# A routed attention and expert kernel: a new start on TensorE, the first expert pair moved among the last batches, and the last table in nine parts

**Trace summary.** How to read it: one execution, slowest core, us unless ns; L and a number is a source line. 1 busy time by engine, 2 the same in 40 slices (tenths; PEclk the granted TensorE clock), 3 DMA queues, 4 the chain that set the end, 5 groups by cost and what they waited for, 6 DMA issues and landing times.

```text
span 242.7 us, 6067 instructions
## 1 busy us (share of the span) xinstructions
PE 218.1 (90%) x1783; PEld 204.3 (84%) x1783; DVE 169.9 (70%) x737; ACT 147.5 (61%) x359; POOL 154.1 (63%) x196
## 2 busy tenths in 40 slices
PE   0797999999999999969998999999999999999800
PEld 0586999999999999959988999999999999999700
DVE  4869888879789987545998666676666676655500
ACT  2346989979999899875544544555544555534300
POOL 7713877787878777766677655566555566576430
PEclk9999999999999999999999999999999999999985
DMA  5999982423242447995997756645653566675200
GB/s 150 286 297 348 299 290 102 157 102 146 102 153 105 158 164 237 384 356 199 297 299 214 209 148 197 192 124 170 172 158 107 170 166 176 184 172 172 84 0 0
DMA packets 33855, 45.19 MB, mean 186 GB/s; under 512 B 3980, under 2 KB 27792, under 8 KB 33825
## 3 DMA queue, kind: packets, MB, share of 16 engines
q1 hardware_dynamic: 26736, 27.82, 40.9%
q0 software_dynamic: 6368, 16.85, 19.4%
q10 hardware_dynamic: 720, 0.14, 0.3%
HBM read 24.39 MB, written 20.86 MB: 186 GB/s over the span
## 4 chain that ended last, share of the span: by engine, by line
PE 74%; DVE 8%; DMA 5%; issue 3%; POOL 2%; ACT 2%; ACTq 1%; POOLq 1%; SPq 0%; DVEq 0%
PE bank L1004 19%; PE bank L883 7%; PE bank L892 6%; PE bank L898 5%; PE bank L986 5%; PE bank L988 5%; PE bank L987 5%; PE bank L906 4%; PE bank L897 3%; PE bank L918 3%; PE bank L875 3%; PE bank L919 3%; PE bank L920 3%; PE bank L967 3%; DMA bg_sb<-in_L_ffn_bg_dram 2%
## 5 line engine op out<-in xcount | busy, mean ns | idle before, releaser
L423 POOL DMA_INDIRECT out_dram<-rows x71 | 69.2, 974 | 45.2 <-DVE rows L794 32.0
L411 POOL DMA_INDIRECT sorted_rows<-rows,place x64 | 63.6, 994 | 19.9 <-issue 17.6
L1004 PE MATMUL bank<-w_sb,hidden 128*128 x568 | 70.0, 276 | 0.0
L1004 PEld LDWEIGHTS bank<-w_sb,hidden 128*128 128x128 f32 x568 | 66.5, 192 | 0.2
L509 ACT ACTIVATE hidden<-bank,h_scale 128x512 f32<-128x512 f32 x64 | 42.9, 687 | 9.8 <-PE bank L988 9.8
L517 ACT ACTIVATE tanh_y<-bank 128x256 f32<-128x256 f32 (+1 forms) x39 | 14.2, 364 | 44.8 <-PE bank L1004 44.8
L986 PE MATMUL bank<-xs_hi,w_hi 128*128 128x256 f16 x128 | 34.9, 273 | 2.5 <-DVE xs_lo L773 1.0
L987 PE MATMUL bank<-xs_lo,w_hi 128*128 128x256 f16 x128 | 34.9, 273 | 0.0
L988 PE MATMUL bank<-xs_hi,w_lo 128*128 128x256 f16 x128 | 34.9, 273 | 0.0
L782 DVE SCALAR_TENSOR_TENSOR y_gate<-tanh_y,bank 128x256 f32<-128x256 f32 (+1 forms) x39 | 15.5, 397 | 26.9 <-ACT tanh_y L517 26.6
L883 PE MATMUL bank<-wgv,xnT 128*128 128x136 f32 x128 | 22.0, 298 | 0.1
(11 more groups left out here) (161 smaller groups left out, 451.5 us busy)
## 6 DMA issues: line engine op xcount, KB each, us to landing
rows<-sorted_rows SPq DMA_DIRECT2D x32, 386.0 KB, 3.8
sorted_rows<-pad_row SPq DMA_DIRECT2D x9, 386.0 KB, 9.6
rows<-in_L_attn_X_dram SPq DMA_DIRECT2D x6, 512.0 KB, 7.3
w_all<-in_L_ffn_W_dram SPq DMA_DIRECT2D x1, 2048.0 KB, 11.0
w_sb<-in_L_ffn_W_dram SPq DMA_DIRECT2D x4, 512.0 KB, 10.1
rows<-in_L_ffn_W_dram SPq DMA_DIRECT2D x7, 256.0 KB, 3.4
rows<-sorted_rows SPq DMA_DIRECT2D x7, 193.0 KB, 2.9
out_dram<-rows POOLq DMA_INDIRECT x71, 3.3
```

What stands on the lines that cost most here:

```text
L411: pool.indirect_dma_start(out=buf[:, :], in_=rows[:, t, :], in_offset=None, out_offset=bass.IndirectOffsetOnAxis(ap=place[:, t:t + 1], axi ...
L423: pool.indirect_dma_start(out=out_rows, in_=tile_in[:, k % RC, h, 0:D], in_offset=None, out_offset=bass.IndirectOffsetOnAxis(ap=tile_in[:, ...
L1004: last = pe.matmul(DOWN[s][:, h * D:(h + 1) * D], own_h, w2_sb[:, c, bass.ds(own[k], D)], start=(c == 0), stop=(c == HC - 1))
```

**Old kernel.**

| what | value |
|---|---|
| time, median of 3 | 242.49 us |
| the profiled execution | 244.43 us, its span 242.7 us |
| PE (matmul) busy | 218.1 us, 90% of the span |
| DVE busy | 169.9 us, 70% |
| POOL busy | 154.1 us, 63% |
| ACT busy | 147.5 us, 61% |
| chain that ended last | PE 74%, DVE 8%, DMA 5%, issue 3% |
| scores of the third and of the fourth batch (PE L898) | at 21.68 and 24.45 us |
| an up product of 256 f16 columns (PE L986 to L988), start to next start | 0.11 us (190.40 to 190.51 us) |
| TensorE's first product | transpose of x at 5.90 us |

**Reference program.**

```python
# x: (32, 256, 128) float32; Wq, Wk: (128, 64); Wv: (128, 128)
# W1: (8, 128, 512); W2: (8, 512, 128); Wg: (128, 8); bg: (8,)
xn = layernorm(x)
Q, K, V = xn @ Wq, xn @ Wk, xn @ Wv
scores = where(causal, Q @ K^T, -inf) / sqrt(64)
s = softmax(scores) @ V
expert = argmax(xn @ Wg + bg)                    # one of 8 for each of the 8192 tokens
h = gelu(xn @ W1[expert], approximate=True)
y = h @ W2[expert]
out = x + s * silu(y)
```

**Change tried.**

- A tile of ones is set by VectorE, and TensorE multiplies it by itself ten times (seven before the transposes of Wq and Wk, three behind them) into a bank that is not read.
- The five weight transfers get three semaphores in place of one, and Wq and Wk are issued first.
- In the first slots (up to `s` = 1) TensorE does `y` and the scores ahead of `v` and the next transpose, and ScalarE its softmax ahead of the copies of `v` and of the transpose. Statistics of the batches are spread over other slots, the addition of epsilon moves from GpSimd to VectorE, and GpSimd's small constants stand behind the first five reciprocal roots.
- The first eight batches are counted in two groups of four in place of two, two and four.
- The up products of item 0 stand in slot 31 ahead of the probabilities' transpose, and the last ranks stand behind the transpose of item 1.
- The last table, computed in five parts in steps of items 1 to 5, is computed in nine in steps of items 1 to 9.

```diff
@@ -51,8 +51,10 @@
     LN = [[0], [1], [2, 3], [4, 5], [6, 7]] + [list(range(b, b + 4)) for b in range(8, B, 4)]
     ln_of = {b: g for g, bs in enumerate(LN) for b in bs}
 
-    stats_slot = {b: (b - 8) // 2 - 1 if b < 16 else b - 13 for b in range(8, B)}
-    RT = [[0, 1], [2, 3]] + [list(range(b, b + 4)) for b in range(4, B, 4)]
+    stats_slot = {b: (-5, -5, -4, -4, -1, -1, 0, 0)[b] if b < 8 else (b - 8) // 2 + 1 if b < 16 else b - 12
+                  for b in range(B)}
+    norm_slot = {b: (-4, -3, -2, -2)[b] if b < 4 else b - 4 for b in range(B)}
+    RT = [list(range(b, b + 4)) for b in range(0, B, 4)]
     rt_of = {b: g for g, bs in enumerate(RT) for b in bs}
 
...
             def rstd_of(g):
                 t0, t1 = 2 * LN[g][0], 2 * LN[g][-1] + 2
-                pool.wait_ge(moments_ready, g + 1)
-                pool.tensor_scalar(var_eps[:, t0:t1], moments[:, t0:t1, 1], EPS, None,
-                                   ALU.add).then_inc(eps_added, 1)
                 pool.wait_ge(eps_added, g + 1)
                 pool.tensor_tensor(rstd[:, t0:t1], var_eps[:, t0:t1], neg_half[:, 0:t1 - t0],
...
 
             for g in range(5):
                 rstd_of(g)
-                if g == 1:
-                    small()
+            small()
+
             def send_out(k):
                 pool.wait_ge(out_ready, k + 1)
...
         @block.scalar
         def _(act):
-            act.dma_start(wgv[:, 0:E], Wg).then_inc(w_loaded, 16)
-            act.dma_start(wgv[:, E:E + D], Wv).then_inc(w_loaded, 16)
-            act.dma_start(wq_sb[:, :], Wq).then_inc(w_loaded, 16)
-            act.dma_start(wk_sb[:, :], Wk).then_inc(w_loaded, 16)
-            act.dma_start(bg_sb[:, :], bg_row.partition_broadcast(P)).then_inc(w_loaded, 16)
+            act.dma_start(wq_sb[:, :], Wq).then_inc(wqk_loaded, 16)
+            act.dma_start(wk_sb[:, :], Wk).then_inc(wqk_loaded, 16)
+            act.dma_start(wgv[:, E:E + D], Wv).then_inc(wgv_loaded, 16)
+            act.dma_start(wgv[:, 0:E], Wg).then_inc(wgv_loaded, 16)
+            act.dma_start(bg_sb[:, :], bg_row.partition_broadcast(P)).then_inc(bg_loaded, 16)
...
@@ -517,13 +520,11 @@
                 act.activation(tanh_y[:, s, 0:n], DOWN[s][:, 0:n], ACT.Tanh, scale=0.5).then_inc(tanh_ready, 1)
 
             def slot(s):
-                if 0 <= s + 3 < B:
+                if s == FIRST:
+                    weights_out()
+                if s > 1 and s + 3 < B:
                     xnT_out(s + 3)
-                if s == -3:
-                    weights_out()
-                if s == -2:
-                    product_out()
-                if 0 <= s + 2 < B:
+                if s > 1 and s + 2 < B:
                     v_out(s + 2)
                 if 0 <= s + 1 < B:
                     y_out(s + 1)
@@ -531,6 +532,13 @@
                     probsT_out(s - 1)
                 if 0 <= s < B:
                     softmax(s)
+
+                if 0 <= s + 2 and s <= 1:
+                    v_out(s + 2)
+                if 0 <= s + 3 and s <= 1:
+                    xnT_out(s + 3)
+                if s == -3:
+                    product_out()
                 if SUMS <= s < SUMS + 4:
                     sum_w1(s - SUMS)
                 if 0 <= s - 2 < B and on_scalar(s - 2):
@@ -560,6 +568,10 @@
                     dve.bn_aggr(moments[:, 2 * b, :], stats[:, 2 * b, :])
                     last = dve.bn_aggr(moments[:, 2 * b + 1, :], stats[:, 2 * b + 1, :])
                 last.then_inc(moments_ready, 1)
+                t0, t1 = 2 * LN[g][0], 2 * LN[g][-1] + 2
+                dve.wait_ge(moments_ready, g + 1)
+                dve.tensor_scalar(var_eps[:, t0:t1], moments[:, t0:t1, 1], EPS, None,
+                                  ALU.add).then_inc(eps_added, 1)
 
             def normalise(b):
...
                 then(dve.tensor_copy(units[:, 0:E], left_i[:, :]))
+
+            def last_edges():
                 then(dve.scalar_tensor_tensor(units[:, E:2 * E], units[:, 0:E], -2.0, left[:, :], ALU.mult,
                                               ALU.add))
                 then(dve.tensor_tensor_scan(edges[:, :], zeros[:, :], units[:, :], 0.0, ALU.add, ALU.add))
...
                 dve.tensor_scalar(where[:, 0:E], prior[:, :], 2.0, None, ALU.mult)
+
+            def last_shifts():
                 dve.tensor_scalar(taken[:, 0:1], edges[:, E - 1:E], 2.0, 1.0, ALU.mult, ALU.add)
                 then(dve.tensor_scalar(where[:, 2 * E:2 * E + 1], edges[:, E - 1:E], -2.0, float(2 * VOID),
                                        ALU.mult, ALU.add))
...
+
             def last_rows():
                 i0 = EARLY
-                dve.tensor_reduce(expert[:, :], beyond[:, :, :], AX.X, ALU.add)
-                then(dve.tensor_reduce(moved[:, :], shifted[:, :, :], AX.X, ALU.add))
                 dve.tensor_scalar(expert_i[:, i0:ITEMS], expert[:, :], float(P), None, ALU.mult)
                 dve.tensor_copy(single_expert_i[:, :], expert[:, LATE:UNITS])
                 then(dve.tensor_scalar(along[:, :], unit_no[:, :], edges[:, E - 1:E], 2.0, ALU.min, ALU.mult))
@@ -757,6 +777,7 @@
                 dve.tensor_scalar(item_row_i[:, i0:ITEMS], row_f[:, :], float(P), None,
                                   ALU.mult).then_inc(table_ready, 1)
 
+            dve.memset(idle[:, :], 1.0).then_inc(idle_ready, 1)
             dve.wait_ge(consts_ready, 2)
             dve.tensor_scalar(not_below[:, :], below[:, :], -1.0, None, ALU.add).then_inc(below_ready, 1)
 
@@ -799,23 +820,18 @@
             def slot(s):
                 if 0 <= s - 3 < B and not on_scalar(s - 3):
                     att_out(s - 3)
...
-                if 0 <= s + 4 < B:
-                    normalise(s + 4)
-                if s < -1:
-                    for g in ((0, 1), (2,), (3,), (4,))[s - FIRST]:
-                        for b in LN[g]:
-                            stats_of(b)
-                        moments_of(g)
-                for b in range(8, B):
-                    if s == stats_slot[b]:
-                        stats_of(b)
+                if s in (0, 1):
+                    max_of(s)
+                for b in range(B):
+                    if s == norm_slot[b] and s != 0:
+                        normalise(b)
                 for g in range(len(RT)):
                     if s == RT[g][-1] + 1:
                         placing(g)
                 for g in range(len(RT)):
                     if s == RT[g][-1] - 1:
                         if g == 0:
-                            dve.wait_ge(w_loaded, 80)
+                            dve.wait_ge(bg_loaded, 16)
                             dve.wait_ge(consts_ready, 5)
                         choose(g)
                     if s == RT[g][-1]:
@@ -830,11 +846,15 @@
                     name_pairs()
                 if s in LOWS:
                     w1_lo_of(LOWS.index(s))
-                if 0 <= s < B:
+                if 1 < s < B:
                     max_of(s)
-                for g in range(5, len(LN)):
-                    if s == stats_slot[LN[g][-1]]:
-                        moments_of(g)
+                for b in range(B):
+                    if s == stats_slot[b]:
+                        stats_of(b)
+                        if b == LN[ln_of[b]][-1]:
+                            moments_of(ln_of[b])
+                if s == 0:
+                    normalise(4)
 
             for i, s in enumerate(SLOT):
                 if s is not None:
@@ -845,21 +865,30 @@
                     split_xs(item(i, -1))
                 if item(i, 2) is not None:
                     combine(item(i, 2))
-                if s == B:
+
+                if item(i) == 1:
                     last_tiles()
-                if s == B + 1:
+                if item(i) == 2:
                     last_units()
-                if s == B + 2:
+                if item(i) == 3:
+                    last_edges()
+                if item(i) == 4:
                     last_places()
-                if s == B + 3:
+                if item(i) == 5:
+                    last_shifts()
+                if item(i) == 6:
                     last_names()
-                if s == B + 4:
+                if item(i) == 7:
+                    last_moves()
+                if item(i) == 8:
+                    last_sums()
+                if item(i) == 9:
                     last_rows()
 
         @block.tensor
         def _(pe):
             def weights():
-                pe.wait_ge(w_loaded, 80)
+                pe.wait_ge(wqk_loaded, 32)
                 pe.transpose(RB[0:DQ, 0:P], wq_sb[:, :], ident[:, :]).then_inc(wT_done, 1)
                 pe.transpose(RB[0:DQ, P:2 * P], wk_sb[:, :], ident[:, :]).then_inc(wT_done, 1)
 
@@ -877,6 +906,8 @@
 
             def v_of(b):
                 pe.wait_ge(xnT_ready, b + 1)
+                if b == 0:
+                    pe.wait_ge(wgv_loaded, 32)
                 if b >= 1:
                     pe.wait_ge(v_ready, b)
```

(65 more changed lines are left out.)

**After the run.** The edit saved 1.5% of the run time.

| kernel | time, median of runs | ratio to before, 95% interval |
|---|---|---|
| before | 242.95 us, 4 runs (241.60 to 243.49) | |
| after | 239.71 us, 4 runs (239.15 to 240.18) | 0.9852 [0.9808, 0.9896] |

The change makes the kernel faster by 1.5%, 3.2 us by the medians. The forecast was 234.7 us with a range of 231.5 to 238.8 us: the direction was right, and the gain was less than half of what was forecast. The profiled execution after took 239.71 us.

A forecast was written before the change was run, and what follows sets the result against it. The prediction took head waits and half-rate TensorE, then TensorE's own pace, with long VectorE table parts later, to set the end. 242.5 - 5.5 (head) - 1.2 (first pair) - 1.1 (table) = 234.7 us, range 231.5 to 238.8.

The forecast's parts named there:

- The head: Up to the third batch's scores: start moves from 21.68 us to 15 to 16.5 us, winning 5 to 6.5 us.
- about 8 us of work and 2 to 3 us of waits: Head: TensorE's full-rate work up to the third batch's scores, plus unavoidable hops through other engines, landing at 15 to 16.5 us.
- The table: Five pairs from 114.43 to 132.31 us: nine shorter parts on VectorE give back most of 1.3 us, summed as 1.1 us.
- The move of the first pair: Middle: first pair's up products, moved among the last batches, fill perhaps 1.2 us of TensorE's idle time.
- because what follows is paced by TensorE: After the head: all 5 to 6.5 us lie on the path, as TensorE sets the pace, 2.77 us a batch.
- The forecast's way to the slower side: Ones don't raise the rate, early head meets W1 transfer, late table holds back pairs' loads: about 243.5 us; slower, chance 0.02.

**Why the prediction was wrong in size.**

The change took the kernel from 242.95 to 239.71 us. The main cause is the head: the third batch's scores start 4.9 us earlier, of which 1.8 us hang on the products of ones (without them the kernel took 241.75 us). The other 3.1 us came with the earlier weights, the new order and the dropped counting round together, and no run splits them. About 1.3 us more were won by the table in nine parts. But 2.0 us of these 6.2 us were given back, 1.2 us where VectorE was already full and 0.8 us where the first pair was moved. The forecast summed 5.5 + 1.2 + 1.1 = 7.8 us and had neither loss. The two losses, the 1.2 us that the move did not win and 0.6 us of the head are 3.8 us of the 4.6 us that are missing from the forecast gain; most of the rest is the 0.7 us by which the traces show more lead than the medians.

- The head, forecast at 5 to 6.5 us, gave 4.9 us. The mechanism was right: with the products of ones the first real product runs at full rate (the first V products 0.73 us and not 1.27 us), and without them these products took 1.27 us again. The forecast gave TensorE about 8 us of work and 2 to 3 us of waits up to these scores; from 5.60 us on the trace shows 9.0 us busy and 2.2 us idle, so it is the work that was put too low. The idle time has one main place. The lead (by how much the same product starts earlier than in the kernel before) was 6.0 us at the second batch's scores and fell to 4.9 us at the third's: ScalarE now does the softmax ahead of the copy of the next transpose, and TensorE waits 1.58 us for that copy at 15.42 us. No run tried the old order there; but with the additions of epsilon back on GpSimd the maximum ahead of that softmax came 0.25 us earlier, the wait fell to 1.38 us, and the third batch's scores came 0.25 us earlier too.
- By the Trainium skill, "TensorE: Matmul & The Clock Gate", "Back-to-back issue gap" in Part 2, a product of N columns is followed by the next after N / 1.2 ns while the clock is cold and after N / 2.4 + 2.5 ns when it is warm; worked out from that, as an estimate, 0.43 us for 512 columns cold and 0.11 us for 256 warm. The trace agrees: the seven products of 512 columns stand 0.40 us apart on average from 1.51 to 4.32 us, and the up products of 256 columns, later, 0.11 us.
- The table, forecast at 1.1 us: in nine parts the second to the seventh down product take 16.6 us and in five 17.8 us, worth 1.2 us in the trace and 1.1 us in the medians. Right.
- The move of the first pair, forecast to win 1.2 us, cost 0.8 us in the trace. This step failed most, by 2.0 us. It counted TensorE's idle time between the phases as time that work could fill. Nobody there waited for the up products: the chain runs from the last scores over VectorE's maximum, ScalarE's softmax, its table load of 1.28 us and the first GELU to the second up. Put ahead of the transpose of batch 30, the up products made ScalarE wait 2.53 us on its way to that softmax. With the move undone the stretch from the last scores to the first down product took 7.94 us instead of 8.74 (and 7.95 us in the kernel before); with the same products just behind that transpose and the attention it took 7.86 us. The whole kernels took 239.32 and 239.12 us against 239.71 us, gains too small to be clear of the spread. So the order was the cost, and the idle time was worth 0.1 us.
- That all of the head's lead would last, "because what follows is paced by TensorE", was the second failed step. TensorE had been busy throughout in the kernel before, but VectorE needed 3.21 us from the score maximum of batch 19 to that of batch 20, against TensorE's 2.77 us a batch; VectorE fell up to 1.75 us behind (from the start of a batch's scores to its maximum), and TensorE did not wait. The new head puts statistics off to later slots, and there 1.27 us more stand between these two maxima: 4.44 us, VectorE is 2.2 us behind, and TensorE waits. The lead falls by 1.22 us in four batches, 0.66 us at batch 22 and 0.51 us at batch 25. With the additions of epsilon taken off VectorE it fell by 0.87 us. With the statistics of batches 19 to 31 one slot earlier the loss at batch 22 was gone and one of 0.8 us came at batch 8, while the 0.5 us at batch 25 stayed; the kernel took 240.57 us, 0.9 us more. So the place of the statistics is shown as the cause of the first part; that the second is VectorE's backlog is read from the traces and not shown by a run. The same loss of 1.3 us came in the kernel without the products of ones, whose lead was only 3.0 us, so it isn't the price of running further ahead.
- The forecast's way to the slower side had products of ones that do not raise the rate and a late table that holds back the loads of pairs; V's first products ran at 0.73 us for four, and the second to the seventh down product stand at TensorE's own pitch of 3.31 us.

Where the statistics of the later batches could stand without any loss stays open; the one other place that was tried lost as well.

**What to carry to other kernels.**

Idle time of the bottleneck engine between two phases is worth only what its successor chain allows: before moving work into it, follow who waits for the moved work and who waits for what it is moved in front of. Work put off from a head isn't free afterwards: an engine with room on average (VectorE was 82% busy from 25 to 70 us of the kernel before) can be over the pitch in a few slots, and the distance from one of its periodic operations to the next, read slot by slot, shows where. A ledger of the lead, the start of the same operation in both traces, splits a change of many parts into its gains and losses before any run, as far as one execution of each kernel can; a loss that it shows can have two places, and a run that removes one shows the other.

**What the runs showed of the hardware.**

Products of ones that nobody reads made TensorE run at its full rate when the first real product came at 4.32 us; without them V's products in this head took 1.27 us for four, and only 0.63 us from 12.40 us on. The granted clock in the windows says 1.00 in the first 12 us of the kernel before, where V's products run at half rate, so in a head the durations have to be read, not that column. The wait that the moved pair leaves, 1.77 us with TensorE idle, stands in six of the traces after the change, and in five of them the up products behind it ran at the full rate. In the sixth, of the kernel with epsilon added on GpSimd, the granted clock was 0.50 after it (1.2 of 2.4 GHz) and the twelve up products took 2.46 us instead of 1.32 us. It is probably not a single event: the mean granted clock was 0.971 in three of that kernel's four executions, this one among them, and 0.977 or more in every fast execution of the others. Only one of the three has a trace, and why this kernel and not the others stays open.

ScalarE's table load took 1.28 us in each of these traces. The Trainium skill, "ScalarE: Activation LUTs", "What ACT_TABLE_LOAD costs", gives 1283 ns for it and 1380 ns of drain besides. The load agrees; the drain doesn't show here, since the load starts 0.38 us after the start of the copy before it, and the GELU 0.01 us after the load's end.
